# A Mamba scan with a routed feed-forward beside it: VectorE's order in a quarter, B loads, ScalarE's order and the next chunk's softplus moved

## What was changed

Six edits go together.

1. VectorE's quarter in iterations 1 to 3 is written in another order: scan, gate, weigh of the pair before, scan, d_bu of the next quarter, up. The last weigh stands behind the quarters.
2. `load_b` is issued half a body earlier in SyncE's order, and where B goes through PSUM it waits for ScalarE's copy of the row before rather than for VectorE's d_bu.
3. ScalarE's copy of B and first decay of the next quarter stand ahead of pieces 19 to 25 in iterations 1 and 2.
4. ScalarE's two Ln stand behind all quarters in iterations 1 and 2 as well (they did in iteration 0).
5. VectorE's softplus slots 26 to 30 stand among the late pairs in iterations 1 and 2. ScalarE's copy of the expert output, which uses the same buffer, waits for them.
6. The last body of the hardware loop is written out.

```diff
--- before.py
+++ after.py
@@ -55,6 +55,7 @@
     LAST_BODIES = 3
     SH = 64
     LOGS = 25
+    AHEAD = range(19, 26)
     SHARED = 4
     LATE = PAIRS - SLOTS * (BODIES - 1)
     LOADS = [(PAIRS + SLOTS - 1 - s) // SLOTS for s in range(SLOTS)]
@@ -313,9 +314,11 @@
                 quarter(k // SLOTS, k % SLOTS)
                 piece(k)
             if first < BODIES:
-                with eng.Fori(first, BODIES) as i:
+                with eng.Fori(first, BODIES - 1) as i:
                     for c in range(SLOTS):
                         quarter(i, c)
+                for c in range(SLOTS):
+                    quarter(BODIES - 1, c)
 
 
         @block.sync
@@ -347,7 +350,11 @@
 
             def load_b(p, i, hf):
 
-                wait_alone(sp, dbu_done[hf], (i + p * BODIES) * 2 + FREE)
+                before, body = (p - 1, BODIES - 1) if isinstance(i, int) and i == 0 else (p, i - 1)
+                if b_in_psum(before, body):
+                    wait_alone(sp, b_ps_ready, b_copies(before, body, hf))
+                else:
+                    wait_alone(sp, dbu_done[hf], (i + p * BODIES) * 2 + FREE)
                 sp.dma_start(b_rep[:, hf, :], bc_dram[p % 2][bass.ds(i * HALVES + hf, 1), :].to_broadcast([P, T])) \
                     .then_inc(b_arrived[hf], 16)
 
@@ -394,10 +401,13 @@
                     load_x(p + 1)
                 if scan:
                     sp.wait_ge(bc_written, 16 * (p + 1))
+                    load_b(p, 0, 0)
 
                 def quarter(i, c):
-                    if scan and c % 2 == 0:
-                        load_b(p, i, c // 2)
+                    if scan and c == 0:
+                        load_b(p, i, 1)
+                    elif scan and c == 2 and not (isinstance(i, int) and i == BODIES - 1):
+                        load_b(p, i + 1, 0)
                     if moe and isinstance(i, int) and i == 1 and c == 0:
                         sp.wait_ge(w_written, 16 * (m + 1))
                         for j in range(SLOTS):
@@ -609,6 +619,8 @@
 
                 for k in range(KH):
                     sca.wait_ge(o_ready, m * KH + k + 1)
+                    if k == 0 and m + 2 < CH:
+                        sca.wait_ge(dt_ready, 2 * (m + 3))
                     nc.scalar.activation(o_fm[:, k, :], out_ps[k][:], ACT.Copy,
                                          scale=gb_col[:, k:k + 1]).then_inc(ofm_ready, 1)
 
@@ -680,19 +692,26 @@
                 scan, moe = p < CH, p > 0
                 m = p - 1
 
+                def first_decay(i, c):
+                    if c % 2 == 0 and b_in_psum(p, i):
+                        copy_b(p, i, c // 2)
+                    decay(p, i, c, 0)
+
+                def runs_ahead(k):
+
+                    return moe and p + 1 < CH and k in AHEAD
+
                 def quarter(i, c):
-                    if scan and c % 2 == 0 and b_in_psum(p, i):
-                        copy_b(p, i, c // 2)
-                    if scan:
-                        if p == 0 and i == 0 and c == 1:
-                            sca.wait_ge(dt_ready, 2)
-                        decay(p, i, c, 0)
+                    if scan and not (isinstance(i, int) and runs_ahead(i * SLOTS + c - 1)):
+                        first_decay(i, c)
                     if moe and not (isinstance(i, int) and i == 0):
                         pair_tanh(m, (i - 1) * SLOTS + c, c % 2)
                     if scan:
                         decay(p, i, c, 1)
 
                 def piece(k):
+                    if runs_ahead(k):
+                        first_decay((k + 1) // SLOTS, (k + 1) % SLOTS)
                     if scan and moe and k == 0:
                         sca.wait_ge(gated, p)
                         for b in range(DB):
@@ -703,7 +722,7 @@
                         router(m, k)
                     if scan:
                         gate_piece(p, k)
-                    if p + 1 < CH and (moe or k != LOGS + 1):
+                    if p + 1 < CH and k != LOGS + 1:
                         pre_piece(p + 1, k - 1)
 
                 if scan:
@@ -711,8 +730,8 @@
                     if moe:
                         sca.wait_ge(moe_ready, p * KH)
                 at_quarters(sca, p, quarter, piece)
-                if not moe:
-                    pre_piece(1, LOGS)
+                if p + 1 < CH:
+                    pre_piece(p + 1, LOGS)
                 if moe:
                     for j in range(PAIRS - LATE, PAIRS):
                         pair_tanh(m, j, j % 2)
@@ -1127,18 +1146,32 @@
                 def quarter(i, c):
                     pair = moe and not (isinstance(i, int) and i == 0)
                     j = (i - 1) * SLOTS + c
-                    if scan:
+                    if not moe:
                         inputs(p, i, c)
-                        if not moe and (i > 0 or c > 0):
+                        if i > 0 or c > 0:
                             beside(i * SLOTS + c - 1)
                         unit(p, i, c, 0)
-                    if pair:
-                        pair_gate(m, j, c % 2)
-                        pair_up(m, j, c % 2)
-                    if scan:
                         unit(p, i, c, 1)
-                    if pair:
-                        pair_weigh(m, j, c, i)
+                    elif not scan:
+                        if pair:
+                            pair_gate(m, j, c % 2)
+                            pair_up(m, j, c % 2)
+                            pair_weigh(m, j, c, i)
+                    else:
+                        if isinstance(i, int) and i == 0 and c == 0:
+                            inputs(p, i, c)
+                        unit(p, i, c, 0)
+                        if pair:
+                            pair_gate(m, j, c % 2)
+                            if not (isinstance(i, int) and i == 1 and c == 0):
+                                pair_weigh(m, j - 1, (c + SLOTS - 1) % SLOTS, i if c > 0 else i - 1)
+                        unit(p, i, c, 1)
+                        if c < SLOTS - 1:
+                            inputs(p, i, c + 1)
+                        elif not (isinstance(i, int) and i == BODIES - 1):
+                            inputs(p, i + 1, 0)
+                        if pair:
+                            pair_up(m, j, c % 2)
 
                 def piece(k):
                     if moe:
@@ -1151,12 +1184,19 @@
                             finish(m - 1)
                     if scan:
                         gate_piece(p, k)
-                    if p + 1 < CH and (moe or k - 1 < 26):
+                    if p + 1 < CH and k - 1 < 26:
                         pre_piece(p + 1, k - 1)
 
                 at_quarters(dve, p, quarter, piece)
+                if scan and moe:
+                    pair_weigh(m, PAIRS - LATE - 1, SLOTS - 1, BODIES - 1)
                 late = list(range(PAIRS - LATE, PAIRS)) if moe else []
-                for j in late[:2]:
+                for j in late[:1]:
+                    late_pair(m, j)
+                if moe and p + 1 < CH:
+                    pre_piece(p + 1, 26)
+                    pre_piece(p + 1, 27)
+                for j in late[1:2]:
                     late_pair(m, j)
                 if not moe:
 
@@ -1167,8 +1207,13 @@
                 if not moe:
                     for k in range(29, QUARTERS):
                         pre_piece(1, k)
+                elif p + 1 < CH:
+                    pre_piece(p + 1, 28)
                 for j in late[2:3]:
                     late_pair(m, j)
+                if moe and p + 1 < CH:
+                    pre_piece(p + 1, 29)
+                    pre_piece(p + 1, 30)
                 if scan:
                     residual(p)
                 for j in late[3:]:
```

## The program it belongs to

```python
h = _layernorm(x) * (1 + ca) + sa
x = x + ga * mamba(h)          # selective state space scan
h = _layernorm(x) * (1 + cb) + sb
x = x + gb * experts(h)        # 64 experts, top 8, and a shared one

# mamba: inner width 512, 16 states, dt rank 128
u, gate = split(h @ in_proj_w.T)
u = silu(causal_conv4(u) + conv_b)
dt_r, Bm, Cm = split(u @ x_proj_w.T)
dt = softplus(dt_r @ dt_proj_w.T + dt_proj_b)
state = exp(dt * A) * state + (dt * u) * B     # for each token, 512 x 16 states
y = sum_n state * C + u * D
out = (y * silu(gate)) @ out_proj_w.T

# experts: every expert is computed for every token, with weight 0 where it is not routed
inter = silu(x @ gate_w[e].T) * (x @ up_w[e].T) * W[:, e]
out = sum_e inter @ down_w[e].T  +  sigmoid(.) * shared(x)
```

## The kernel as it stood

| | us |
|---|---|
| median of 3 runs (1148.19 to 1149.66) | 1148.52 |
| the profiled execution | 1148.71 |
| its span, first to last instruction | 1146.9 |
| busy in the span: PE, DVE, POOL, ACT | 983.8, 938.6, 638.7, 396.3 |

### One profiled run, no edit

How to read it: one execution, slowest core, us unless ns; L and a number is a source line. 1 busy time by engine, 2 the same in 40 slices (tenths; PEclk the granted TensorE clock), 3 DMA queues, 4 the chain that set the end, 5 groups by cost and what they waited for, 6 DMA issues and landing times.

```text
span 1146.9 us, 10776 instructions
## 1 busy us (share of the span) xinstructions
PE 983.8 (86%) x2392; PEld 430.4 (38%) x2392; DVE 938.6 (82%) x1253; ACT 396.3 (35%) x639; POOL 638.7 (56%) x530
## 2 busy tenths in 40 slices
PE   7756775858989988958989988969999999999997
PEld 3222222523333433623433433623333355444443
DVE  5899999799999899699999899699999975443443
ACT  3434464233443632233443632243333312111111
POOL 0178788276878857076878857079888840000000
PEclk8988899988999999998999989989999999999999
DMA  4211121323544542332644542334555532443441
GB/s 153 58 46 55 55 66 37 110 87 89 154 129 130 153 128 82 116 115 79 163 129 129 154 128 83 103 109 137 165 155 161 159 115 74 133 131 121 136 120 64
DMA packets 84496, 129.44 MB, mean 113 GB/s; under 512 B 11740, under 2 KB 32860, under 8 KB 84324
## 3 DMA queue, kind: packets, MB, share of 16 engines
q1 hardware_dynamic: 84144, 128.41, 37.8%
q10 hardware_dynamic: 308, 0.54, 0.2%
HBM read 126.01 MB, written 2.90 MB: 112 GB/s over the span
## 4 chain that ended last, share of the span: by engine, by line
DVE 37%; PE 31%; issue 9%; ACT 2%; DVEq 1%; ACTq 0%
DVE states L942 11%; PE bank L1316 9%; PE bank L1305 9%; DVE d_bu L927 8%; PE bank L1294 7%; DVE inter L969 4%; DVE bank L959 4%; DVE act L950 3%; PE bank L1352 2%; ACT bank L592 1%; PE bank L1265 1%; DVE bank L879 1%; DVE dt L908 1%; PE bank L1289 1%; DVE z_gate L849 1%
## 5 line engine op out<-in xcount | busy, mean ns | idle before, releaser
L474 POOL TENSOR_TENSOR prod<-states,c_repl 128x512 f32<-128x512 f32 x256 | 354.1, 1388 | 216.5 <-DVE states L942 215.5
L942 DVE TENSOR_TENSOR_SCAN states<-bank,carry,d_bu 128x512 f32<-128x512 f32 x248 | 313.3, 1276 | 28.0 <-DVE d_bu L927 14.0
L592 ACT ACTIVATE bank<-dt,a_neg 128x512 f32<-128x512 f32 x256 | 176.2, 690 | 401.3 <-DVE states L942 401.0
L1305 PE MATMUL bank<-h_moe,w_gu 128*128 128x512 f32 x512 | 258.2, 628 | 56.4 <-DVE bank L959 56.1
L1294 PE MATMUL bank<-h_moe,w_gu 128*128 128x512 f32 x512 | 251.8, 615 | 10.5 <-issue 8.1
L483 POOL TENSOR_TENSOR y<-y,prod 128x512 f32<-128x512 f32 x192 | 245.8, 1280 | 17.5 <-ACT y L699 1.5
L1316 PE MATMUL bank<-inter,w_down 128*128 128x512 f32 (+1 forms) x528 | 248.3, 593 | 1.4 <-DVE inter L969 1.4
L1305 PEld LDWEIGHTS bank<-h_moe,w_gu 128*128 128x128 f32 x512 | 95.1, 195 | 203.8 <-DVE bank L959 105.5
L606 ACT ACTIVATE act<-bank 128x512 f32<-128x512 f32 x132 | 77.1, 584 | 229.6 <-PE bank L1294 206.9
L1294 PEld LDWEIGHTS bank<-h_moe,w_gu 128*128 128x128 f32 x512 | 97.2, 197 | 143.3 <-issue 126.4
L959 DVE TENSOR_TENSOR bank<-act,bank 128x512 f32<-128x512 f32 x132 | 91.8, 696 | 70.5 <-PE bank L1305 60.0
(11 more groups left out here) (158 smaller groups left out, 651.2 us busy)
## 6 DMA issues: line engine op xcount, KB each, us to landing
w_gu<-pair_w SPq DMA_DIRECT2D x132, 256.0 KB, 2.7
w_rep<-w_scratch SPq DMA_DIRECT2D x264, 128.0 KB, 3.0
w_down<-pair_w SPq DMA_DIRECT2D x132, 128.0 KB, 2.5
b_rep<-bc_scratch SPq DMA_DIRECT2D x64, 256.0 KB, 4.2
c_repl<-bc_scratch SPq DMA_DIRECT2D x64, 256.0 KB, 4.6
x_tok<-x_in SPq DMA_DIRECT2D x4, 512.0 KB, 3.5
out_dram<-x_mid SPq DMA_DIRECT2D x4, 512.0 KB, 3.1
w_in<-in_proj SPq DMA_DIRECT2D x1, 1024.0 KB, 7.8
```

What stands on the lines that cost most here:

```text
L474: nc.gpsimd.tensor_tensor(prod[:, r, e, :], states[:, hf, d, :], c_repl[:, hf, :], ALU.mult).then_inc(prod_done[hf], 1)
L592: nc.scalar.activation(da_bank(p, i, e)[:], dt[p % 2][:, d, :], ACT.Exp, scale=a_neg[:, d, bass.ds(i * HALVES + c // 2, 1)]).then_inc(da_r ...
L942: v.tensor_tensor_scan(states[:, hf, d, :], da_bank(p, i, e)[:], d_input[:, e, :], carry[:, d, bass.ds(i * HALVES + hf, 1)], ALU.mult, ALU ...
L1305: last = mm(up_ps[:], w_gu[:, s, k * 2 * P + P:(k + 1) * 2 * P], h_moe[:, k, :], start=(k == 0), stop=(k == KH - 1))
```

## On the chip

New time over old: 0.965, so faster.

The changed kernel takes 1108.88 us, the median of four executions (1107.48 to 1110.82), beside 1148.8 for the kernel before on the same chip: a ratio of 0.965, 95% interval 0.964 to 0.967. Predicted were 1109.2.

The account below looks back on a forecast made before the run. VectorE was taken to set the pace except where TensorE does, in the x_proj and dt stretch and the seam. 1148.71 - 30.6 (iterations 1 and 2) - 8.9 (iteration 3) = 1109.2 us; own range 1102 to 1116, overall 1101 to 1123.

Parts of the forecast that it names:

- The quarter: VectorE's reordered quarter without dependent neighbours: 5.29 us instead of 5.68, saving 0.39 to 0.40; 0.50 in iteration 3's loop.
- Rival (c): VectorE's quarters: gaps move instead of going, each operation still starting 0.1 to 0.2 late; 1136 us, chance 0.03.
- (a): TensorE doesn't fit into the quarter, two waits making it some 5.45 us; 1119 us, chance 0.17.
- (d): C lands late in iterations 1 to 3, scans wait for GpSimd's products; slower, 1160 us with 8.8 landing; chance 0.03.
- Quarter 27 to the last scan: Iterations 1 and 2: 37.8 us with four softplus pieces becomes 23.5 without them, -14.3.
- Quarters 4 to 17: Iterations 1 and 2: 13 x 0.40 = 5.1 saved, less 0.7 for late copies of B, -4.4.
- Quarters 17 to 27: Iterations 1 and 2: TensorE has no hole and sets the stretch, 61.2 us instead of 62.5, -1.3.
- AHEAD: ScalarE's decay ahead of its four dt operations: costed at nothing under TensorE's lateness, up to +5 without that cover.
- B costed only for its wait and for C: B's load in iterations 1 to 3 waits only for ScalarE's copy, long done; C behind it between 0 and +3, taken as 0.
- Quarters 0 to 3: Each iteration's start: d_bu beside GpSimd takes 2.29 instead of 1.21, against gaps saved; +0.5, bounds -0.8 and +3.
- Seam: Between iterations 1 and 2's last scan and the next first scan: softplus moved in delays the attention projection; +4.2, ends +3.5 to +12.
- Iteration 3's seam: Iteration 3 after its last scan, without softplus: up(28) starts at +3.5 instead of +0.15, costing +3.4.

Follow-up runs that it names:

- the exchange of two operations: Changed kernel with only up and the next d_bu exchanged, so each quarter's first scan reads the operation just ahead of it: 1116.11 us.
- The experiment on body 0: Changed kernel with d_bu back at the start of its quarter, behind the pieces, only in body 0 of iterations 1 to 3: 1114.02 us.
- the softplus alone: Kernel before with only the softplus and ScalarE's two Ln moved into the seam and the eighth body written out: 1130.94 us.

## Review

### Why the prediction was right, and where not

**The quarter** (5.29 predicted, 5.28 measured, in iteration 3's loop too). Right, and by its reason: the exchange of two operations brings the hole back. Rival (c) is out, and (a) as well, since TensorE follows 5.28. (d) did not come either, though C was late once in each iteration, at quarter 4, where GpSimd waits for it 1.48, 0.64 and 0.80 us; the kernel before has no such wait, and no scan waits for it:

```profile
258.84 1.27 POOL L484 TENSOR_TENSOR prod<-states,c_repl 128x512 f32<-128x512 f32 x1 [1.48 <-DMA c_repl<-bc_scratch]
```

The prediction had C with 3 us to spare; why it was late was not tested.

**Quarter 27 to the last scan** (-14.3, measured -14.29) right.

**Quarters 4 to 17** (-4.4, measured -3.23). The 0.7 set aside for late copies of B was 1.9, and 1.2 in iteration 2: the 0.90 at quarter 8, 0.52 at a convolution, and a longer norm root in quarter 4 (10.34 against 9.77; 9.68 in iteration 2, which is why that one lost less).

**Quarters 17 to 27** (-1.3, measured -0.56). That TensorE sets them was right; it took 0.7 more than reckoned, with stalls of 2.04, 1.15, 0.79, 0.80, 0.79 and 2.37 before the gate product where 1 to 1.7 were said. That the new order is not what shortens them is shown by 61.38 with the old one.

**AHEAD, costed at nothing.** Wrong, and hidden in the total because the edit was there. I had asked what ScalarE's order does to scans and tanh, which TensorE's lateness covers, and not what it does to d_bu, behind which `up` now stands. "Up to +5 bare" is what it was worth, 4.9 and 5.4 an iteration, and nothing covered it. The three holes before d_bu in the trace of before, 0.61 to 1.33, would have told that the copy was late already.

**B costed only for its wait and for C.** The text had its early load as harmless; without it the new order loses 11.8. So edits 1, 2 and 3 are one edit: the first gains 3.8 alone, the other two nothing without it, and the three together, on top of the softplus, 22.1 (1130.94 to 1108.88).

**Quarters 0 to 3** (+0.5, bounds -0.8 and +3; measured -2.25, -1.70, -2.14). The term that failed, in sign and outside its bounds. The earlier trace rows show a d_bu of 2.29 and I took it that d_bu is long whenever GpSimd works; it is long when GpSimd started first. The experiment on body 0 takes back 5.2 of the 6.1 that the three iterations gained; how much of that is scans standing behind their d_bu again was not tried apart.

**Seam** (+4.2 in bounds of +3.5 to +12; measured +5.50). The attention projection came at 17.63 where 17.45 was said, 0.2 of the 1.3 missing. The rest is behind it: the x_tok sum of 2.34 beside GpSimd's product, and TensorE's 1.18 for the weigh that stands behind the norm. I had put the remaining pieces under the projection's 7.07 us and forgotten whom their result releases.

**Iteration 3's seam** (+3.4, measured +4.86; 3.1 to 5.1 in the ten other runs with the new order). Right within that spread, whose cause stays open.

**Iteration 0 and the set-up** (0). Iteration 0 as said, to 0.5. The set-up's 2.24 is mostly this execution's, as the 56.6 to 58.2 of the others suggest.

The total was met because misses cancel: against the prediction, quarters 0 to 3 gave 7.6 more in the three iterations, while the other stretches of iterations 1 and 2 gave 5.8 less, iteration 3's others 0.7 less, and set-up and iteration 0 took 2.7. That is luck. And the two steps that were costed wrongly, AHEAD and B, did not show in it, because their edits were there and prevented the loss. The eighth body written out, said to cost nothing, was never run alone; with the old order and it (the softplus alone), iteration 3's last quarters take 5.59 and 5.76 instead of 5.79 to 5.88, and the iteration 0.6 less.

### What to carry over

When an operation is moved ahead on a full engine, ask of each of its inputs whether it is there that much sooner, and what now stands behind it: here the new order gains 22 us together with an early load and copy of B, and 4 without. A hole that costs nothing in the old order can be the warning. Put an operation between writer and reader on VectorE where one is free to move. Beside GpSimd, let the engine with no slack begin first.
